# Accumulating DMAs that wait for their results directly, without a memset on GpSimd between them

## The diff under test

The memset ahead of each of the 64 accumulating DMAs is left out. The wait on `y_ready` that stood at the memset now stands at the DMA, and the DMA's wait for the memset is gone with it.

```diff
             for m in range(NT):
                 n = NX + m
                 pool.wait_ge(y_ready, m + 1)
-                link(pool.memset(idle[:, :], 0.0))
                 pool.indirect_dma_start(out_rows,
                                         bass.IndirectOffsetOnAxis(ap=xg[:, n % XB, TOK:TOK + 1].bitcast(U32), axis=0),
                                         y[:, m % YB, :], None, compute_op=ALU.add).then_inc(added[m % YB], 16)
```

## What the kernel has to compute

```python
x = L0_attn_mu
xn = _layernorm(x, axis=-1)
x = x + attn(xn) + ffn(xn)

def ffn(input):                       # E = 8 experts, D = 128, H = 256, TOP_K = 2
    probs = softmax(einsum('bsd,de->bse', input, Wg))
    top_vals, top_idx = top_k(probs, 2)
    top_vals = top_vals / sum(top_vals)
    ...
    h = relu(einsum('ebsd,edh->ebsh', xm, W1) + b1)
    y = einsum('ebsh,ehd->ebsd', h, W2) + b2
    return sum(y * scores over the experts)
```

## The kernel as it stood

| | |
|---|---|
| time, median of 3 runs | 411.6 us (411.24 to 411.89) |
| time of the profiled execution | 410.59 us |
| its span | 408.9 us |
| granted TensorE clock, mean | 0.92 |
| PE busy | 361.1 us (88%) |
| DVE busy | 317.5 us (78%) |
| ACT busy | 285.7 us (70%) |
| POOL busy | 235.7 us (58%) |
| accumulating DMAs (L547), 64 | 100.4 us, mean 1568 ns |
| memsets ahead of them (L546), 64 | 21.1 us, mean 329 ns |

### Its profile

How to read it: one execution, slowest core, us unless ns; L and a number is a source line. 1 busy time by engine, 2 the same in 40 slices (tenths; PEclk the granted TensorE clock), 3 DMA queues, 4 the chain that set the end, 5 groups by cost and what they waited for, 6 DMA issues and landing times. The chain is left out here.

```text
span 408.9 us, 9987 instructions
## 1 busy us (share of the span) xinstructions
PE 361.1 (88%) x2697; PEld 325.4 (80%) x2697; DVE 317.5 (78%) x1337; ACT 285.7 (70%) x729; POOL 235.7 (58%) x416
## 2 busy tenths in 40 slices
PE   1699999799999999999949799989999999999990
PEld 0689896577777777778728789989999999999990
DVE  2469976899999899999997826567888878888782
ACT  3676671888999988989938837766666666666660
POOL 4846866000277777777950000008888888888884
PEclk9955655999999999999978989999999999999996
DMA  5991000000122222222103222223445555554432
GB/s 147 270 265 48 2 1 2 0 1 27 34 81 72 73 73 86 88 84 72 54 1 79 55 60 63 60 53 48 67 67 69 65 68 74 66 73 65 56 35 26
DMA packets 48790, 26.85 MB, mean 66 GB/s; under 512 B 7136, under 2 KB 47584, under 8 KB 48736
## 3 DMA queue, kind: packets, MB, share of 16 engines
q1 hardware_dynamic: 37472, 17.73, 16.7%
q0 software_dynamic: 11264, 8.50, 14.8%
HBM read 13.52 MB, written 12.68 MB: 64 GB/s over the span
## 5 line engine op out<-in xcount | busy, mean ns | idle before, releaser
L547 POOL DMA_INDIRECT out<-y,xg x64 | 100.4, 1568 | 18.6 <-POOL idle L546 18.6
L878 ACT ACTIVATE hid<-ps,u 128x128 f32<-128x128 f32 x256 | 73.0, 368 | 44.2 <-PE ps L673 44.2
L766 PE MATMUL ps<-w,hid 128*128 (+1 forms) x620 | 85.2, 277 | 3.0 <-ACT hid L878 1.8
L521 POOL DMA_INDIRECT sorted_rows<-rows,slot x64 | 68.4, 1069 | 21.7 <-issue 19.8
L766 PEld LDWEIGHTS ps<-w,hid 128*128 128x128 f32 x620 | 76.5, 192 | 4.8 <-issue 3.4
L673 PE MATMUL ps<-xgT,u 128*128 128x128 f32 x512 | 69.3, 278 | 2.4 <-ACT hid L878 1.2
L673 PEld LDWEIGHTS ps<-xgT,u 128*128 128x128 f32 x512 | 62.1, 191 | 5.1 <-issue 2.7
L1236 DVE TENSOR_TENSOR z<-ps,b2rep 128x128 f32<-128x128 f32 x155 | 39.0, 286 | 30.6 <-PE ps L766 24.6
L546 POOL MEMSET idle<- 128x1 f32 x64 | 21.1, 329 | 49.3 <-DVE y L1259 49.3
L1205 DVE COPY u<-w 128x258 f32 x128 | 45.7, 357 | 0.1
L1103 DVE TENSOR_TENSOR u<-ps,bsb 128x512 f32<-128x512 f32 x64 | 39.7, 684 | 4.7 <-PE ps L597 3.5
(11 more groups left out here) (188 smaller groups left out, 806.8 us busy)
## 6 DMA issues: line engine op xcount, KB each, us to landing
xg<-sorted_rows SPq DMA_DIRECT2D x91, 65.5 KB, 2.0
x<-in_L_attn_mu SPq DMA_DIRECT2D x16, 256.0 KB, 5.2
out<-x SPq DMA_DIRECT2D x16, 256.0 KB
w<-in_L_ffn_W SPq DMA_DIRECT2D x1, 1024.0 KB, 7.3
w<-in_L_ffn_W SPq DMA_DIRECT2D x2, 512.0 KB, 7.4
sorted_rows<-rows,slot POOLq DMA_INDIRECT x64, 2.4
out<-y,xg POOLq DMA_INDIRECT x64, 3.4
b2rep<-in_L_ffn_b SPq DMA_DIRECT2D x1, 512.0 KB, 5.2
```

Source lines behind the costliest of these rows:

```text
L521: pool.indirect_dma_start(sorted_rows, bass.IndirectOffsetOnAxis(ap=slot[:, j:j + 1], axis=0), rows[:, j, :], None).then_inc(sent, 16)
L547: pool.indirect_dma_start(out_rows, bass.IndirectOffsetOnAxis(ap=xg[:, n % XB, TOK:TOK + 1].bitcast(U32), axis=0), y[:, m % YB, :], None, ...
L766: last = pe.matmul(psY[n % 2][:, i * D:(i + 1) * D], hid[:, n % 2, i * HC + c, :], w, start=(c == 0), stop=(c == HC - 1))
L878: last = nc.scalar.activation(hid[:, n % 2, m, :], psH[n % 2][:, m * P:(m + 1) * P], ACT.Relu, bias=bias)
```

## Forecast, written ahead of the run

The prediction took GpSimd and TensorE to run at nearly the same pace in the last third, with GpSimd setting the end. Savings of 1.0 us over about 16 tiles and 0.3 us at the end gave 410.3 us, between 408.5 and 412.0.

## On the chip

Run time stayed within half a per cent, up by 0.39%.

The changed kernel takes 412.35 us (median of 22 runs, 411.35 to 413.29); the kernel before, timed again beside it, 411.01 us (median of 22 runs, 408.16 to 411.89). The ratio is 1.0039, with a 95% interval of 1.0026 to 1.0052: the change costs about 0.4%, which is 1.6 us by the ratio and 1.3 us by the medians. The profiled execution has a span of 410.3 us, against 408.9 us before.

What follows compares the result with a forecast made beforehand.

Steps and rivals of the forecast that it cites:

- GpSimd's step: Spacing of GpSimd's accumulating DMAs: 1.55 us instruction plus 0.30 us gap makes 1.85 us, saving 0.10 us while results wait.
- The three final steps: Last three DMAs at the kernel's end, where GpSimd sets the pace: 0.10 us saved each, 0.3 us together.
- GpSimd falls behind by a few hundredths per tile: Last third of the kernel: GpSimd starts a DMA every 1.95 us, TensorE a tile every 1.89 us.
- 1.0 us is won: GpSimd's last unbroken run, about 16 tiles: about 0.06 us counts per tile, as TensorE sets the pace below 1.89 us.
- The strongest way to the other side: VectorE's weight copies: sooner DMAs slow both copies of a tile, giving about 414.5 us; chance of slower 0.15.
- The price of 0.05 us on every tile: Cost assumed if both weight copies of a tile became slow: 0.05 us more on each of 64 tiles.

## Afterwards

### Why the prediction was wrong

The main cause of the slowdown is that one DMA in eight, that of the main tiles 8k+5, now collides with one weight copy on VectorE. Without the memset this DMA starts 0.28 us after its result instead of 0.44 to 0.54 us. The copy that it meets starts 0.58 to 0.62 us into the DMA instead of 0.31 to 0.51 us, and takes 0.53 to 0.56 us instead of 0.28 or 0.29 us. TensorE waits for this copy at the one place in eight tiles where its program loads 16 expert numbers into registers right behind that wait, and then stands idle for 0.2 to 0.4 us. Its waits of that kind grew from 0.2 us to 2.4 us in all. From the first layer of the first main tile to that of the last the kernel lost 2.0 us; behind that it won 0.7 us; 1.3 us of loss remain.

Four runs show this. With the memset put back at 8 of the 64 tiles only, those whose DMA meets that copy, the kernel took 411.15 us, no slower than the kernel before (ratio 0.9987, 0.9961 to 1.0012). With the memset left out at those 8 tiles only, it took 413.29 us (ratio 1.0042, 1.0014 to 1.0070). With TensorE's register loads left out, the copies stayed stretched, but the changed kernel took 408.53 us and the kernel before 409.87 us: the loss was gone, and the change gained.

Point by point:

- *GpSimd's step falls from 1.95 to 1.85 us, since 0.30 us remain between two indirect DMAs.* Right: the last two DMAs start at 402.24 and 404.09 us.
- *The three final steps give 0.3 us.* Right in kind, too small: the last DMA now starts 0.83 us after its result instead of 1.55 us, a gain of 0.7 us. The queue was already shorter when the final tiles came: the fourth DMA from the end started 0.46 us after its result instead of 0.73 us.
- *GpSimd falls behind by a few hundredths per tile; in the body TensorE takes over at 1.89 us per tile and 1.0 us is won.* This is the step that failed. The sum took every tile for alike and left out the step of each group of eight at which TensorE loads registers: 2.12 us before, 2.47 us after, seven times 0.36 us lost. The other steps gave back 0.5 us and not 1.0 us. Nor did GpSimd fall further behind from tile to tile before the change: eight tiles took TensorE 15.9 us on average, where GpSimd needs 8 * 1.95 = 15.6 us, and the DMAs of the tiles 8, 16, 24 and so on to 56 all started 0.54 to 0.55 us after their results. In all, the body, from the first layer of the first main tile to that of the last, went from 125.5 to 127.5 us. With the loads left out it took 123.6 us with the change and 124.9 us without it. So a gain of the forecast's size was there without the loads, though not spread evenly: 0.7 of the 1.3 us lie in the steps into the tiles 8k (one profiled execution each).
- *The strongest way to the other side: the DMA shifts against the weight copies and stretches both in each tile, for 414.5 us.* The shift against the copies was the right mechanism, with another price and in another place. The change did not stretch more copies: of 128, those over 0.33 us fell from 41 to 35, and what all of them took beyond 0.29 us each fell from 8.9 to 7.3 us. It stretched others, and seven of them stood where a delay counts. The price of 0.05 us on every tile counted stretched copies; the question was which copy.
- *410.3 us, between 408.5 and 412.0 us.* The kernel took 412.35 us, 0.35 us above the range; timed beside each other the two kernels differ by 0.39% (0.26% to 0.52%).

Left open is a part of the 0.36 us by which the step grew. Measured from the first layer of tile 8k, the copy ends 0.14 to 0.30 us later, 0.23 us in the mean. The other 0.13 us lie between the end of the copy and the second layer (1.67 to 1.70 us before, 1.71 to 1.91 us after). The trace shows no event of the register loads, so how their time is made up, and when the sequencer began them, was not seen. It may be that they themselves take longer beside a DMA that runs at another phase; no run delayed the copy alone, without shifting a DMA, and so the two are not told apart. That the loads are needed for the loss is shown by the runs without them.

### What to carry to other kernels

When a change moves the start of a recurring transfer by a tenth or two of a microsecond, don't price it by the mean duration of the operations beside it: list which instance of them it will meet, and look for the periodic step (here every eighth tile, with register loads on the busiest engine) that has no slack behind it. A useless-looking delay can hold two engines in a phase that suits them. If such a delay is to go, look first at the loads that leave no slack: in runs without them the same change gained 1.3 us by the medians (spreading them over the tiles was not tried).

### What the runs showed of the hardware

Two things were unexpected. First, how sharply the phase decides. Of VectorE's copies (128x258, float32) in the six traces, those that started up to 0.46 us after a DMA's start took 0.28 to 0.32 us, and with one exception those that started 0.52 to 0.86 us after it all ended 1.14 to 1.19 us after it, whenever they had started. The border lies at about 0.51 us: of 39 copies that started 0.50 to 0.52 us after a DMA, 29 took 0.28 to 0.30 us and 10 were held until 1.15 us. Three of the seven copies that decide here started at 0.51 us in the kernel before, so it had stood at the edge of the loss all along. The Trainium skill, "SBUF — State Buffer", section "Who interferes with whom", says that a copy of VectorE in a two-port mode and GpSimd exclude each other from a shared pair of ports, and that whoever comes first keeps it for the whole instruction. The traces here agree that a copy waits instead of slowing down in proportion; they differ in the length, since the copies end 0.4 us before the DMA's instruction does (1.15 against 1.55 us) and those that start 0.12 us into it are not held at all. That these ports are what holds the copy is not shown by any run here.

Second, the memset's own duration said little: it was recorded with anything from 0.10 to 0.70 us, while the DMAs that it separated kept their spacing of 1.95 us where results were waiting. The Trainium skill, "Perfetto Trace Analysis", section "GPSIMD Engine Instruction", advises to time GpSimd's instructions by the spacing of their starts; the runs agree: 1.95 us with the memset and 1.85 us without it.
